# Four attentions of a two-layer decoder: score chunks, row-maximum buffers and key-tile groups re-cut

## The edit

Score buffers become two of 512 columns (one bank each) and the ring grows from 3 to 5 banks. The exponential therefore works on 512 columns at a time. `probs` holds two key tiles per buffer, and the product with v is issued for two key tiles at once, in the middle of the next pair's score chunks; x0a keeps one key tile (`group=1`). In the cross-attentions the last 65 keys of up to seven query tiles share one ring bank and one row-maximum instruction. In the causal ones the units are cut from the diagonal backwards, so that the diagonal band and the one before it lie side by side, and a bias band is added by matmuls of 256 columns where it was twice 128. Units are spread over score chunks in proportion to their width; the places where the plan switches heads and turns the maxima move forward by a key tile.

```diff
+              band_dram=None, key_row=None, mask_sb=None, mask_flag=None, neg_eye=None,
+              ident_bf=None, group=2):
...
-        return [(max(lo, first_q(kt)), hi) for lo, hi in cols_of(T, CHUNK) if hi > first_q(kt)]
+        return [(max(lo, first_q(kt)), hi) for lo, hi in cols_of(T) if hi > first_q(kt)]
...
-    UNITS = [(i, c, lo, hi) for i in range(NT)
-             for c, (lo, hi) in enumerate(cols_of((i + 1) * P if causal else nk))]
+    GROUPS = [list(range(kt, min(kt + group, KT))) for kt in range(0, KT, group)]
+    NG = len(GROUPS)
...
+    def key_pieces(i):
+        n = (i + 1) * P
+        return [(max(hi - BANK, 0), hi) for hi in range(n, 0, -BANK)]
...
+    UNITS = []
+    if causal:
+        UNITS = [("keys", i, c, lo, hi) for i in range(NT) for c, (lo, hi) in enumerate(key_pieces(i))]
+    else:
+        whole, rest = nk // BANK, nk % BANK
+        at_once = BANK // rest
+        for i0 in range(0, NT, at_once):
+            tiles = range(i0, min(i0 + at_once, NT))
+            UNITS += [("keys", i, c, c * BANK, (c + 1) * BANK) for i in tiles for c in range(whole)]
+            UNITS.append(("rest", tiles, whole, whole * BANK, nk))
...
-    SWITCH = 5 if causal else 9
+    SWITCH = 4 if causal else 8
     TURN = SWITCH + 2
...
+    width = [hi - lo for _, (lo, hi) in STEPS]
+    late_steps, early_steps = range(FIRST_OF[SWITCH]), range(FIRST_OF[SWITCH], NC)
+    split = NU - int(round(NU * sum(width[n] for n in late_steps) / sum(width)))
...
-            for n in chunks_here:
+        for g, kts in enumerate(GROUPS):
+            steps = range(FIRST_OF[kts[0]], FIRST_OF[kts[-1] + 1])
+            for n in steps:
                 events.append(("score", n))
-                some(chunks_here[-1] - n + 2)
...
+                if n in LATE and k + 1 < H:
+                    events += [("unit", 1, u) for u in LATE[n]]
+                if n in EARLY and k + 2 < H:
+                    events += [("unit", 2, u) for u in EARLY[n]]
+                if n == steps[len(steps) // 2]:
+                    if g > 0:
+                        events.append(("v", 0, g - 1))
+                    elif k > 0:
+                        events.append(("v", 1, NG - 1))
+            if 2 in kts and k > 0:
                 events.append(("out", 1))
-            if kt == TURN and k + 1 < H:
+            if TURN in kts and k + 1 < H:
                 events.append(("max", 1))
...
-    RING = 3
+    RING = 5
+    BANKS = 2
...
+    PAD = -2 * PER_HEAD % RING
...
+    def bank_of(n, k):
+        return (n + PAD * (k // 2)) % RING
+    def freed_by(n, k):
+        first = START[k // 2 * 2] if k > 1 else 0
+        return n - RING + 1 if n - first >= RING or k < 2 else min(n - RING + 1 + PAD, first)
...
-        probs = [m.sb(f"probs{b}", [P, T]) for b in range(2)]
+        probs = [[m.sb(f"probs{b}_{n}", [P, T]) for n in range(group)] for b in range(2)]
...
-        scores = [m.ps(f"scores{b}", [P, CHUNK]) for b in range(2)]
+        scores = [m.ps(f"scores{b}", [P, BANK]) for b in range(BANKS)]
...
-                    if mode == "rel":
-                        for x in (i - 1, i):
-                            if x >= 0 and lo <= x * P < hi:
-                                for t in range(PARTS):
-                                    adds.append((bank[:, x * P - lo:(x + 1) * P - lo], flip[:, :],
-                                                 band_m[b][:, t, (x - i + 1) * P:(x - i + 2) * P]))
...
+                    at_least(pe, emptied, free)
+                    w = hi - lo
+                    for n, i in enumerate([at] if kind == "keys" else at):
+                        last = pe.matmul(bank[:, n * w:(n + 1) * w], q_max[b][0:rows_m, i * P:(i + 1) * P],
+                                         k_max[b][0:rows_m, lo:hi], start=True, stop=True, skip_group_check=True)
+                        if general:
+                            last = pe.matmul(bank[:, n * w:(n + 1) * w], neg_eye[:, :], mask_sb[:, i, lo:hi],
+                                             start=False, stop=True, skip_group_check=True)
+                    if mode == "rel" and hi == (at + 1) * P:
+                        x = 0 if at > 0 else P
+                        for t in range(PARTS):
+                            last = pe.matmul(bank[:, w - 2 * P + x:w], flip[:, :], band_m[b][:, t, x:2 * P],
+                                             start=False, stop=True, skip_group_check=True)
...
                     lo, hi = STEPS[n][1]
-                    bank = scores[n % 2]
-                    base = lo // CHUNK * CHUNK
+                    bank = scores[(b * NC + n) % BANKS]
+                    base = lo // BANK * BANK
                     rows = rows_of(kt)
-                    at_least(pe, expd, h * NC + n - 1)
...
+                    at_least(pe, expd, h * NC + n - BANKS + 1)
+                    last = pe.matmul(bank[0:rows, lo - base:hi - base], k_exp[b][0:rows_e, kt * P:kt * P + rows],
+                                     q_exp[b][0:rows_e, lo:hi], start=True, stop=True)
+                    if mode == "rel":
+                        end = min((kt + 2) * P, T)
+                        if lo < end:
+                            x0, x1 = max(lo, kt * P), min(hi, end)
+                            for t in range(PARTS):
+                                last = pe.matmul(bank[0:rows, x0 - base:x1 - base], flip[:, :],
+                                                 band_e[b][:, t, x0 - kt * P:x1 - kt * P], start=False,
+                                                 stop=True, skip_group_check=True)
...
-                def times_v(kt, h, b):
-                    rows = rows_of(kt)
-                    pe.wait_ge(expd, h * NC + FIRST_OF[kt + 1])
-                    if kt == 0:
+                def times_v(g, h, b):
+                    kts = GROUPS[g]
+                    pe.wait_ge(expd, h * NC + FIRST_OF[kts[-1] + 1])
...
-                    i0 = kt if causal else 0
-                    tile = probs[(b * KT + kt) % 2]
-                    for j in range(4):
...
+                    for kt in kts:
+                        rows = rows_of(kt)
+                        i0 = kt if causal else 0
+                        tile = probs[(b * NG + g) % 2][kt - kts[0]]
...
+                            last_kt = max(k for k in range(KT) if not causal or k <= 12 + j)
+                            src = tile[0:rows, :].rearrange("k (c j q) -> k c j q", c=4, j=4)[:, c0:4, j, :]
+                            mm = pe.matmul(o_ps[32 * j:32 * j + 32, c0 * P:BANK], v_head[b][0:rows, kt, :], src,
+                                           start=kt == 0, stop=kt == last_kt, tile_position=(0, 32 * j))
                     mm.then_inc(pv_done, 1)
...
                     dve.wait_ge(filled, slot + 1)
-                    dve.tensor_reduce(max_part[:, i, c:c + 1], bank[:, 0:hi - lo], op=ALU.max,
-                                      axis=AX.X).then_inc(emptied, 1)
+                    if kind == "rest":
+                        tiles = bank[:, 0:len(at) * w].rearrange("q (i k) -> q i k", k=w)
+                        dve.tensor_reduce(max_part[:, at[0]:at[-1] + 1, c], tiles, op=ALU.max,
+                                          axis=AX.X).then_inc(emptied, 1)
+                    else:
+                        dve.tensor_reduce(max_part[:, at, c:c + 1], bank[:, 0:w], op=ALU.max,
+                                          axis=AX.X).then_inc(emptied, 1)
...
             attention(nc, "x0a", TC, "mask", q_dram, kx_dram, v_sb, o_tok, eye, mask_sb=mask_sb,
-                      mask_flag=flag[0:1, 0:1], neg_eye=neg_eye, ident_bf=eye_bf)
+                      mask_flag=flag[0:1, 0:1], neg_eye=neg_eye, ident_bf=eye_bf, group=1)
```

More of the change, by code:

```diff
@@ L248, in attention @@
 def attention(nc, tag, nk, mode, q_dram, k_dram, v_sb, o_tok, ident, flip=None, bands=None,
-              band_dram=None, key_row=None, mask_sb=None, mask_flag=None, neg_eye=None, ident_bf=None):
+              band_dram=None, key_row=None, mask_sb=None, mask_flag=None, neg_eye=None,
+              ident_bf=None, group=2):
     causal = mode in ("rel", "tri")
@@ L280, in attention @@
     NU = len(UNITS)
-    SWITCH = 5 if causal else 9
+    SWITCH = 4 if causal else 8
     TURN = SWITCH + 2
-    weight = [T - first_q(kt) for kt in range(KT)]
-    split = NU - int(round(NU * sum(weight[:SWITCH]) / sum(weight)))
+    width = [hi - lo for _, (lo, hi) in STEPS]
+    late_steps, early_steps = range(FIRST_OF[SWITCH]), range(FIRST_OF[SWITCH], NC)
+    split = NU - int(round(NU * sum(width[n] for n in late_steps) / sum(width)))
     def shared_out(units, steps):
-        total, given, at, out = sum(weight[s] for s in steps), 0, 0, {}
-        for s in steps:
-            given += weight[s]
+        total, given, at, out = sum(width[n] for n in steps), 0, 0, {}
+        for n in steps:
+            given += width[n]
@@ L292, in shared_out @@
             end = round(len(units) * given / total)
-            out[s] = units[at:end]
```

(164 more changed lines are left out.)

## What the kernel has to compute

```python
# layer 0, causal, with a bias that depends on the distance
scores = jnp.einsum('bhid,bhjd->bhij', q, k)
dist = jnp.clip(i[:, None] - i[None, :], 0, MAX_REL)     # MAX_REL = 128
scores = jnp.where(causal[None, None], scores + rel[:, dist][None], -jnp.inf)
y = jnp.einsum('bhij,bhjd->bhid', jax.nn.softmax(scores, axis=-1), v)
# layer 0, cross
logits = jnp.einsum('bhqd,bhkd->bhqk', qh, kh) / jnp.sqrt(DEPTH) + mask * -1e9   # mask is all 0 here
out = jnp.einsum('bhqk,bhkd->bhqd', jax.nn.softmax(logits, axis=-1), vh)
# layer 1, causal, no bias;  layer 1, cross: keys masked by padding_mask, q and k normalised per head
```

## Where the time went without the edit

| | |
|---|---|
| time, median of 3 (lowest to highest) | 3697.46 us (3694.01 to 3698.16) |
| span of the profiled execution | 3704.2 us |
| busy: TensorE matmul (PE), VectorE (DVE), ScalarE (ACT) | 82%, 63%, 48% of the span |
| mean granted TensorE clock | 0.907 of full speed |
| x1a: VectorE row maxima, 1024 of them | 524.6 us busy, 110.4 us idle before them |
| x1a: ScalarE exponentials, 416 of 1024 columns | 404.7 us busy (1021 ns each), 282.5 us idle before them |
| a0a / x0a / a1a / x1a: first to sixteenth transposition of the maxima | 142.2 to 707.6 / 913.6 to 1518.9 / 2002.0 to 2446.4 / 2745.8 to 3352.5 us |

### Profiler output for the unedited kernel

How to read it: one execution, slowest core, us unless ns; L and a number is a source line. 1 busy time by engine, 2 the same in 40 slices (tenths; PEclk the granted TensorE clock), 3 DMA queues, 4 the chain that set the end, 5 groups by cost and what they waited for, 6 DMA issues and landing times. The chain is left out here.

```text
span 3704.2 us, 59676 instructions
## 1 busy us (share of the span) xinstructions
PE 3055.8 (82%) x19374; PEld 1322.7 (36%) x19374; DVE 2349.3 (63%) x4437; ACT 1768.2 (48%) x2170; POOL 252.2 (7%) x505
## 2 busy tenths in 40 slices
PE   4799999956999999858088999987569999998491
PEld 3355555432333333233062333333213233233471
DVE  3666666448888888355736777736678888883202
ACT  3254444522666666615423666662416666665110
POOL 1000000001000000002211000000200000000103
PEclk9899999976999999969587999998769999999696
DMA  2321212052111111100013222210111111110251
GB/s 90 82 55 46 61 43 56 20 195 76 32 31 35 41 31 31 37 0 0 0 44 86 56 57 51 51 40 0 61 38 32 46 31 31 37 32 27 77 167 51
DMA packets 123821, 183.25 MB, mean 49 GB/s; under 512 B 32249, under 2 KB 93213, under 8 KB 123697
## 3 DMA queue, kind: packets, MB, share of 16 engines
q1 hardware_dynamic: 119984, 175.36, 17.2%
q0 software_dynamic: 1536, 4.20, 0.4%
q10 hardware_dynamic: 2176, 2.10, 0.2%
HBM read 148.50 MB, written 32.25 MB: 49 GB/s over the span
## 5 line engine op out<-in xcount | busy, mean ns | idle before, releaser
L653 DVE TENSOR_REDUCE x1a_max_part<-x1a_ring 128x1 f32<-128x512 f32 (+1 forms) x1024 | 524.6, 568 | 110.4 <-PE x1a_ring L505 102.1
L653 DVE TENSOR_REDUCE x0a_max_part<-x0a_ring 128x1 f32<-128x512 f32 (+1 forms) x1024 | 524.4, 568 | 103.8 <-PE x0a_ring L505 95.7
L628 ACT ACTIVATE x1a_probs<-x1a_scores 128x1024 f32<-128x1024 f32 (+1 forms) x416 | 404.7, 1021 | 282.5 <-PE x1a_scores L531 281.0
L628 ACT ACTIVATE x0a_probs<-x0a_scores 128x1024 f32<-128x1024 f32 (+1 forms) x416 | 404.7, 1021 | 266.2 <-PE x0a_scores L531 264.8
L653 DVE TENSOR_REDUCE a0a_max_part<-a0a_ring 128x1 f32<-128x512 f32 (+3 forms) x640 | 371.2, 607 | 209.5 <-PE a0a_ring L508 105.2
L628 ACT ACTIVATE a0a_probs<-a0a_scores 128x1024 f32<-128x1024 f32 (+7 forms) x384 | 294.4, 775 | 338.8 <-PE a0a_scores L531 169.6
L653 DVE TENSOR_REDUCE a1a_max_part<-a1a_ring 128x1 f32<-128x512 f32 (+3 forms) x640 | 360.7, 606 | 96.0 <-PE a1a_ring L505 61.8
L628 ACT ACTIVATE a1a_probs<-a1a_scores 128x1024 f32<-128x1024 f32 (+7 forms) x384 | 293.3, 774 | 209.9 <-PE a1a_scores L531 144.7
L505 PE MATMUL x1a_ring<-x1a_k_max,x1a_q_max 97*128 97x512 bf16 (+1 forms) x1024 | 315.3, 354 | 53.2 <-DMA x1a_k_max<-kx_parts 33.0
L505 PE MATMUL x0a_ring<-x0a_k_max,x0a_q_max 96*128 96x512 bf16 (+1 forms) x1024 | 314.8, 353 | 42.5 <-DMA x0a_k_max<-kx_parts 23.3
L531 PE MATMUL x1a_scores<-x1a_q_exp,x1a_k_exp 100*128 100x512 bf16 (+1 forms) x832 | 249.0, 382 | 16.7 <-DMA x1a_q_exp<-x1a_max_row 14.7
(11 more groups left out here) (371 smaller groups left out, 3602.2 us busy)
## 6 DMA issues: line engine op xcount, KB each, us to landing
e1x_w<-in_L_ffn_W_dram SPq DMA_DIRECT2D x16, 1024.0 KB
x_mask<-in_mask_1x1xSxS_ff_dram SPq DMA_DIRECT2D x4, 3202.0 KB, 21.7
q_parts<-a0s_parts SPq DMA_DIRECT2D x24, 128.0 KB, 1.8
k_parts<-a0s_parts SPq DMA_DIRECT2D x24, 128.0 KB, 1.8
a0a_q_max<-q_parts SPq DMA_DIRECT2D x16, 192.0 KB, 3.0
a0a_q_max<-q_parts SPq DMA_DIRECT2D x48, 64.0 KB, 2.7
a0a_k_max<-k_parts SPq DMA_DIRECT2D x16, 192.0 KB, 3.2
a0a_k_max<-k_parts SPq DMA_DIRECT2D x48, 64.0 KB, 2.9
```

Source lines behind the costliest of these rows:

```text
L628: act.activation(probs[(b * KT + kt) % 2][0:rows, lo:hi], scores[n % 2][0:rows, lo - base:hi - base], ACT.Exp).then_inc(expd, 1)
L653: dve.tensor_reduce(max_part[:, i, c:c + 1], bank[:, 0:hi - lo], op=ALU.max, axis=AX.X).then_inc(emptied, 1)
```

## Timing with the edit

Change in run time: +2.4%.

The changed kernel takes 3787.76 us (3785.73 to 3789.53) against 3697.81 us for the kernel before in the same comparison: a ratio of 1.0243, 95% interval 1.0228 to 1.0257, 90 us slower. The forecast was 3632 us.

A forecast was written before the change was run, and what follows sets the result against it. TensorE's in-order stream, held up by the other engines, was taken to set the time. Cross-attentions (20 us) and causal stages (55 us) gave about 75 us less, taken as 65: 3632 us, range 3530 to 3735.

The forecast's parts named there:

- The wait that was to go: Cross-attention key tiles: near 0.4 us waiting, mostly for VectorE to empty a ring bank; five banks should take most away.
- the loop estimate: Cross-attentions: score 0.2, handover 0.3, exponential 0.55 to 0.6 us; 6.0 to 6.2 us per x1a pair, about 3.05 per x0a tile.
- The forecast sum: All four stages: 20 us from cross-attentions and 55 us from causal stages, about 75 us less, taken as 65.
- causal stages: a1a and a0a: TensorE covered throughout; gains of 1.5 and 2 us per head, 16 heads each, 55 us.
- The pairing of products: Causal stages: saves starts and ends of products with v and short waits at the narrow last tiles.
- The bands: Causal stages: almost no gain, since six matmuls of 128 columns took 0.34 us, their column time, and the columns stay.
- The counter-case: Two 512-column buffers starve ScalarE and hold TensorE around double products: 6.9 us per x1a pair, 3750 us; slower 0.30.

## Afterwards

### Why the prediction was wrong

**The main cause.** The change halved the score columns that PSUM holds ahead of ScalarE, from two buffers of 1024 to two of 512. Everything else held fixed, two such buffers instead of four cost 183 us (3819.35 against 3636.26 us with a ring of three), and in the kernel before the smaller chunks alone cost 176 us (3873.16 against 3697.47). TensorE works in order: the product with v occupies it for 1.00 us per key tile, and two queued exponentials at 0.52 us each just about cover that, but not the 0.43 us from the start of a score matmul to the start of its exponential (1562.19 to 1562.62). So ScalarE runs dry at every product, and afterwards TensorE waits for ScalarE at the third score. It is the second half that costs: in x0a ScalarE had waited for scores no less before the change (207.5 us without one wait at the start of the stage, 187.2 after), but TensorE's weight loads had waited only 17.5 us for a score buffer in the whole stage, against 360.5 after, about half of it under products that still run.

**The wait that was to go did go, and was worth nothing where it was counted.** The prediction read about 0.4 us per key tile of waiting, mostly for a free ring bank, in a cross-attention, and said five banks would take most of that away. In x0a the units' wait for VectorE fell by about 80 us (from 240.2 to 7.4, less some 160 that only passed under the products with v). But the scores came to wait for ScalarE, for about 160 us (322.7, less as much again under the products), and with the ring put back to three banks a head of the cross-attentions took the same time as with five (41.59 and 41.53 against 41.63 us). Here the time freed on the in-order engine went to its next limit.

**The step that failed: the loop estimate that was to price that next limit.** It named the loop of score, handover and exponential rightly, and put it at 3.05 us per tile in x0a against 3.1 before, and at 6.0 to 6.2 us per pair in x1a against 6.2, for a gain of 0.5 to 1 us per head in the cross-attentions. Timeline of x0a after, one plain tile from product to product:

```profile
1214.48 1.06 PE L557 MATMUL x0a_o_ps<-x0a_probs,x0a_v_head 128*32 128x512 f32 x8
...
1215.48 0.39 PE L521 MATMUL x0a_scores<-x0a_q_exp,x0a_k_exp 99*128 99x512 bf16 x1
...
1215.91 2.19 ACT L636 ACTIVATE x0a_probs<-x0a_scores 128x512 f32<-128x512 f32 x4 [0.94 <-PE x0a_scores L521]
...
1216.56 0.39 PE L521 MATMUL x0a_scores<-x0a_q_exp,x0a_k_exp 99*128 99x512 bf16 x1 [0.26 <-ACT x0a_probs L636]
...
1217.61 1.07 PE L557 MATMUL x0a_o_ps<-x0a_probs,x0a_v_head 128*32 128x512 f32 x8
```

It took 3.13 us: 1.00 for the product, 1.08 from the first score to the third, 1.05 on to the next product. Plain pairs of x1a took 6.19 and 6.20 us, the upper end of the estimate. But the estimate was for plain tiles, and what it was held against were averages over a head. The tile with the output's transposition took 3.56 us in x0a (1210.92 to 1214.48), the pair with it 6.59 in x1a, and the averages came to 3.20 per tile in x0a (41.63/13) where 3.10 had been (40.35/13), and to 6.40 per pair in x1a where 6.22 had been: a loss of 1.28 us per head in x0a and 1.19 in x1a. With only 2 to 3% between the limits old and new, an estimate made of rounded parts, and without what interrupts the loop, could not carry the sign.

The forecast sum was 75 us saved, and the stages lost 91. Of the gap, some 57 us lie in the heads of the cross-attentions (20 forecast, 37 lost), 58 in those of the causal stages (55 forecast, 3 lost) and 52 at the ends.

**A term that was left out: the heads without units.** The sum took a gain per head times all heads. In the last head there are no units to weave in; TensorE before needed about 2.1 us per key tile there, and the loop of two buffers holds it at 2.89, some 10 us over thirteen tiles. The four ends, from the last transposition of the maxima to the last output, cost 7.1, 19.0, 9.2 and 16.9 us (a0a, x0a, a1a, x1a), 52 of the 90 us. In x0a about 3 us of that come from where the stretch begins, a key tile earlier in the new plan, and about 6 from the granted clock, which fell from its upper level to its lower (from 1.00, 2.4 GHz, to 0.50, 1.2 GHz) for some 15 us (the same code at 1.00 took 47.0 instead of 52.9 us); in x1a it was 0.87 on average, and what that cost was not taken apart. With four buffers and the same plan the end of x0a is 35.4 us at a clock of 0.99, so most of it is again the buffers.

**The causal stages.** Forecast were gains of 2 us per head in a0a and 1.5 in a1a; measured a gain of 0.90 and a loss of 1.13. The step that failed here: TensorE showed as busy throughout, so the two small score buffers were charged nothing in these stages. The pairing of products was rightly judged a gain, if of somewhat less: single products made a0a and a1a 1.2 us per head slower. The score buffers took it back: two to four of them (ring three) give a1a 1.94 and a0a 1.03 us per head. The bands were read rightly: three matmuls of 256 columns took 0.33 us (407.33 to 407.66), six of 128 had taken 0.34. Timeline of a0a after:

```profile
407.33 0.49 PE L528 MATMUL a0a_scores<-a0a_band_e,g_c 128*128 128x256 bf16 x3
407.66 0.38 PE L500 MATMUL a0a_ring<-a0a_k_max,a0a_q_max 96*128 96x512 bf16 x1
```

**The counter-case.** The prediction named the starving of ScalarE as the strongest way to a slower kernel, at 3750 us, and gave a slower kernel 0.30. The mechanism was the right one, the culprit only half: it blamed the double product, yet x0a keeps single products and loses as much as x1a, and single products in all stages made the kernel slower still (3824.63 us). Its price did not come out in its parts either: it put 6.9 us on a pair, which took 6.40 on average, and about 100 us on the cross-attentions, which lost 37 in their heads and 36 at their ends; and it took off a causal gain that did not appear.

**Gaps at the same place, and split instructions.** The Trainium skill, page "Perfetto Trace Analysis", section "Optimization Strategy", says that the same gap repeated on the engine that should be saturated can mean too little SBUF or PSUM for the next tile; the trace agrees: in x0a the scores wait for ScalarE at 540 places (some 190 of them only the shadow of a product), while the matmul row shows 96% busy. The same page of the Trainium skill, section "Optimizing Scalar/DVE Operations", says that where ScalarE or VectorE is not saturated but causes bubbles on other engines, breaking up its instructions may let work be completed sooner. Here the measurement bounds that rule: ScalarE was 64% busy in x1a, and breaking its exponentials in two cost 176 us with two buffers; with four buffers of the small size the kernel was 61 us faster than before, along with the other parts of the change.

**Still open.** With four buffers a1a is still 0.58 us per head slower than before (30.21 against 29.63), and x1a, with double products, 1.6 us slower than x0a, with single ones (39.19 against 37.59). Neither was taken apart; over a double product of x1a ScalarE still stood idle for 1.59 us with four buffers (2907.39 us of that trace), but single products with four buffers were not run. Which part of the change makes the kernel with four buffers 61 us faster than the one before was not isolated either.

### What to carry to other kernels

When buffers of a fixed store are shared out anew, price both sides in the consumer's time: the producer's longest uninterruptible piece plus one handover (here 1.00 + 0.43 us) has to fit into what is queued ahead of the consumer (in the last head of x0a two exponentials of 0.52 us were too few, and four were enough). A wait that a change removes counts only down to the next limit of the same in-order engine; if that limit lies within a few per cent, take its size from a stretch of the trace, not from parts. And count the stretches at the ends, where the work that hid a limit is missing, as terms of their own.

### What the runs showed of the hardware

An exponential of 512 columns from PSUM shows 0.60 us, and back to back one starts every 0.52 us (14 in 7.31 us); one of 1024 shows 1.02 us, and one starts about every 0.98 (three in 2.99 us). So splitting a chunk in two costs ScalarE little by itself, 5% of its pace. That half-size chunks nevertheless cost the kernel 176 us was the surprise: with four buffers of 512 in place of two the changed kernel was 183 us faster, so the cost lies in the number of columns that wait in PSUM, not in the instructions.
